# Differential attention: every second chunk of queries joins its two softmaxes before the value product

**Trace summary.** How to read it: one execution, slowest core, us unless ns; L and a number is a source line. 1 busy time by engine, 2 the same in 40 slices (tenths; PEclk the granted TensorE clock), 3 DMA queues, 4 the chain that set the end, 5 groups by cost and what they waited for, 6 DMA issues and landing times. The chain is left out here.

```text
span 5280.9 us, 68238 instructions
## 1 busy us (share of the span) xinstructions
PE 4956.4 (94%) x23980; PEld 3048.0 (58%) x23980; DVE 3436.4 (65%) x5185; ACT 2365.3 (45%) x5308; POOL 2889.6 (55%) x1512
## 2 busy tenths in 40 slices
PE   8899999999999999999999789799996898989799
PEld 4466666666666666666666344577774555555455
DVE  3478788888878888888888455455544444454484
ACT  3255555555555555555555322144442333333332
POOL 0089889898999889898888611166660000000000
PEclk9899999999999999999999888899998999999899
DMA  6611111111111112111110355612201000000101
GB/s 227 215 42 43 32 34 48 43 31 41 39 46 43 26 39 47 42 33 41 39 46 16 77 144 177 161 43 54 71 16 63 24 24 11 19 18 12 56 4 54
DMA packets 229621, 295.69 MB, mean 56 GB/s; under 512 B 83194, under 2 KB 212798, under 8 KB 221766
## 3 DMA queue, kind: packets, MB, share of 16 engines
q1 hardware_dynamic: 227832, 289.45, 19.8%
q10 hardware_dynamic: 1488, 2.40, 0.2%
HBM read 177.91 MB, written 113.87 MB: 55 GB/s over the span
## 5 line engine op out<-in xcount | busy, mean ns | idle before, releaser
L694 POOL TENSOR_TENSOR diff_run_pool<-diff_run_pool,diff_probs 128x768 f32<-128x768 f32 x1053 | 2094.0, 1989 | 231.0 <-ACT diff_probs L522 107.6
L598 DVE TENSOR_REDUCE diff_maxes<-diff_max 128x1 f32<-128x512 f32 (+1 forms) x2880 | 1618.9, 627 | 462.2 <-PE diff_max L424 462.1
L522 ACT ACTIVATE diff_probs<-diff_ring 128x384 f32<-128x384 f32 x3456 | 1388.8, 506 | 842.4 <-PE diff_ring L413 813.9
L449 PE MATMUL diff_out_ps<-diff_probs,diff_vs 128*64 128x384 f32 x6912 | 1242.3, 495 | 0.0
L424 PE MATMUL diff_max<-diff_ks,diff_qs 96*128 96x512 f32 (+1 forms) x2880 | 1161.1, 405 | 33.1 <-DMA diff_ks<-qk_hi 20.5
L413 PE MATMUL diff_ring<-diff_qs,diff_ks 97*128 97x384 f32 x3456 | 984.7, 339 | 1.4 <-ACT diff_qs L529 0.4
L424 PEld LDWEIGHTS diff_max<-diff_ks,diff_qs 96*128 96x128 f32 x2880 | 546.0, 190 | 424.8 <-issue 311.9
L449 PEld LDWEIGHTS diff_out_ps<-diff_probs,diff_vs 128*64 128x64 f32 x6912 | 445.2, 136 | 504.3 <-issue 312.0
L413 PEld LDWEIGHTS diff_ring<-diff_qs,diff_ks 97*128 97x128 f32 x3456 | 653.5, 189 | 96.0 <-ACT diff_probs L522 4.5
L2095 POOL MEMSET ffn_before<- 128x128 f32 x1 | 0.2, 205 | 969.0 <-POOLq L1514 969.0
L1348 DVE TENSOR_REDUCE causal_maxes<-causal_max 128x2 f32<-128x768 f32 (+2 forms) x252 | 219.8, 873 | 260.6 <-PE causal_max L1220 175.0
(11 more groups left out here) (237 smaller groups left out, 5924.0 us busy)
## 6 DMA issues: line engine op xcount, KB each, us to landing
qk_hi<-proj_hi SPq DMA_DIRECT2D x12, 1536.0 KB, 5.8
qk_lo<-proj_lo SPq DMA_DIRECT2D x12, 1536.0 KB, 9.6
diff_qs<-qk_hi SPq DMA_DIRECT2D x64, 288.0 KB, 4.4
o_rows<-diff_normed SPq DMA_DIRECT2D x96, 192.0 KB, 1.9
diff_recip<-row_factors SPq DMA_DIRECT2D x190, 96.0 KB, 2.8
diff_ks<-qk_hi SPq DMA_DIRECT2D x62, 288.0 KB, 6.0
v_rows<-proj_vst SPq DMA_DIRECT2D x12, 768.0 KB, 7.6
diff_qs<-qk_lo SPq DMA_DIRECT2D x32, 288.0 KB, 5.3
```

Source lines behind the costliest of these rows:

```text
L449: mm = pe.matmul(out_ps[VD * j:VD * (j + 1), 0:w], vs[n % 2][:, g, j, :], probs[g % PBUF][:, j, 0:w], start=g == 0, stop=g == STEPS - 1, t ...
L522: act.activation(probs[g % PBUF][:, j, 0:w], ring[at % BANKS][:, 0:w], ACT.Exp, scale=SCALE).then_inc(s_taken, 1)
L598: dve.tensor_reduce(maxes[q % 2][:, j, s:s + 1, h], max_ps[u % MAX_BANKS][:, 0:w], AX.X, ALU.max).then_inc(s_red, 1)
L694: pool.tensor_tensor(to[:, :, 0:w], acc[:, :, 0:w], probs[g % PBUF][:, :, 0:w], ALU.add).then_inc(s_accp, 1)
```

**Old kernel.**

| | us |
|---|---|
| median of 3 runs | 5287.49 (5284.23 to 5287.9) |
| span of the profiled execution | 5280.9 |
| TensorE matmul busy, whole span | 4956.4 (94%) |
| VectorE busy | 3436.4 (65%) |
| GpSimd busy | 2889.6 (55%) |
| ScalarE busy | 2365.3 (45%) |

**Task.**

```python
Q1, Q2 = Q[..., :hd], Q[..., hd:]
K1, K2 = K[..., :hd], K[..., hd:]
scale = hd ** (-0.5)
attn1 = softmax(einsum('bhnd,bhmd->bhnm', Q1, K1) * scale, axis=-1)
attn2 = softmax(einsum('bhnd,bhmd->bhnm', Q2, K2) * scale, axis=-1)
lam = (lam1 - lam2 + LAMBDA_INIT)[None, :, None, None]
out = einsum('bhnm,bhmd->bhnd', attn1 - lam * attn2, V)
```

**Change tried.** Chunks with odd number ("joint") are treated in another way; even ones ("plain") keep the old way. For a joint chunk VectorE reduces each first-pass piece to its negated maximum, and then ScalarE takes the exponential of the same piece in place, in PSUM, with its row sum (`accum_out`); the bank is free after that. The group sums are rescaled to the row's maximum and added, ScalarE takes their logarithm, and the second pass is shifted by -(max + log sum), so that its exponentials are already normalised. The shift of every chunk is now sent in two rounded rows instead of one, and both softmaxes' shifts go through one bank. The exponentials of the two softmaxes of a joint chunk are joined (p1 - lambda p2): two of three key tiles on GpSimd (a multiplication, then an addition), one on VectorE. The value product then takes one operand per key tile: two tiles side by side, and the third in two halves of the queries. Joint chunks have no row sums to add, invert or multiply in. Each batch of TensorE holds five pieces: two plain and three joint within a plain chunk, three plain and two joint within a joint one. The scale of 1/sqrt(32) moves into the projection of the queries.

```diff
+        n, m = (3, 2) if merged(q) else (2, 3)      # plain, joint pieces of a batch
...
 def max_of(u):                                       # TensorE
...
                     if u >= MAX_BANKS:
-                        pe.wait_ge(s_red, u - MAX_BANKS + 1)
+                        if merged(work[u - MAX_BANKS][0]):
+                            pe.wait_ge(s_part, joint_upto[u - MAX_BANKS + 1])
+                        else:
+                            pe.wait_ge(s_red, u - MAX_BANKS + 1)
...
 def pv_batch(e):
+                    if merged(q):
+                        done = merged_before(q) * BATCHES + b + 1
+                        pe.wait_ge(s_joinp, done * JOIN_POOL)
+                        pe.wait_ge(s_joind, done * JOIN_DVE)
+                        g = BATCH * b
+                        for i in range(2):
+                            pe.matmul(out_ps[VD * i:VD * (i + 1), 0:T], vs[n % 2][:, g + i, 0, :],
+                                      probs[(g + i) % PBUF][:, 0, :], start=b == 0, stop=False,
+                                      tile_position=(0, VD * i), skip_group_check=True)
+                        for i in range(2):
+                            part = slice(i * HALF, (i + 1) * HALF)
+                            mm = pe.matmul(out_ps[VD * i:VD * (i + 1), part], vs[n % 2][:, g + 2, 0, :],
+                                           probs[(g + 2) % PBUF][:, 0, part], start=False, stop=b == BATCHES - 1,
+                                           tile_position=(0, VD * i), skip_group_check=True)
+                        mm.then_inc(s_pv, 1)
+                        return
...
 def scores_and_units(e, us):
+                    early = (0, 2, 4, 5) if us and not merged(work[us[0]][0]) else (4, 5)
...
+                def part_sums(us):                   # ScalarE, after the exponentials of the next batch
+                    for u in us:
+                        q, j, s, h = work[u]
+                        if merged(q):
+                            act.wait_ge(s_red, u + 1)
+                            act.activation(max_ps[u % MAX_BANKS][:, 0:w], max_ps[u % MAX_BANKS][:, 0:w], ACT.Exp,
+                                           bias=group_neg[q % STATS][:, s, j, h:h + 1],
+                                           accum_out=group_sum[q % STATS][:, s, j, h:h + 1]).then_inc(s_part, 1)
+                def scale_groups(q):
+                    act.wait_ge(s_gap, merged_before(q) + 1)
+                    act.activation(group_scale[:], group_gap[:], ACT.Exp).then_inc(s_scale, 1)
+                def take_log(q):
+                    act.wait_ge(s_rsum, merged_before(q) + 1)
+                    act.activation(log_sum[:], row_sum[:], ACT.Ln).then_inc(s_log, 1)
...
+                def join(e):                         # VectorE, one key tile of three
+                        dve.scalar_tensor_tensor(out=probs[g % PBUF][:, 0, :], in0=probs[g % PBUF][:, 1, :],
+                                                 scalar=neg_lam[:, ...], in1=probs[g % PBUF][:, 0, :],
+                                                 op0=ALU.mult, op1=ALU.add).then_inc(s_joind, 1)
...
+                    if merged(q):                    # GpSimd, two key tiles of three
+                            pool.tensor_scalar(both[:, 1, :], both[:, 1, :], neg_lam[:, ...], None, ALU.mult
+                                               ).then_inc(s_mul, 1)
+                            pool.wait_ge(s_mul, scaled)
+                            pool.tensor_tensor(both[:, 0, :], both[:, 0, :], both[:, 1, :], ALU.add
+                                               ).then_inc(s_joinp, 1)
```

More of the change, by code:

```diff
@@ L257, in differential_attention, with merged, plain_before, merged_before @@
     add_after = {1: (1,), 3: (2,), 5: (3,)}
-    end_dve = on_dve[:-1] + [13, 14, 16, 17]
-    end_pool = [g for g in range(STEPS) if g not in end_dve]
-    end_after = {1: (1,), 3: (2,), 4: (3, 4), 5: (5, 6)}
     TOTAL = CHUNKS * BATCHES
-    END = CHUNKS - 1
-    def span(q):
-        return q % PER_HEAD * T, T
+    JOIN_DVE = 1
+    JOIN_POOL = BATCH - JOIN_DVE
+    def merged(q):
+        return q % 2 == 1
+    def plain_before(q):
+        return (q + 1) // 2
+    def merged_before(q):
+        return q // 2
     def queries(q):
-        x, w = span(q)
-        return slice(x, x + w)
+        x = q % PER_HEAD * T
+        return slice(x, x + T)
     def keys_of(h):
         return slice(h * FULL, min((h + 1) * FULL, N))
[L276 to L281, removed]
-    for e in range(TOTAL):
-        max_from.append(min(max_from[-1] + PER_BATCH, len(max_work)))
+    def units_of(kind):
+        return [(q, j, s, h) for q in range(CHUNKS) if merged(q) == kind for j in range(2) for s in range(SUB)
+                for h in range(GROUPS)]
+    plain, joint = units_of(False), units_of(True)
+    HEAD_START = 12
+    work = plain[:UNITS] + joint[:HEAD_START]
+    FIRST = len(work)
+    plain, joint = plain[UNITS:], joint[HEAD_START:]
+    unit_from = [FIRST]
+    for e in range(TOTAL):
+        q, b = divmod(e, BATCHES)
+        if e < 3:
+            n, m = 0, 6
+        elif e < 2 * BATCHES:
+            n, m = 4 + (e < 5), 2 + (e % 3 == 0)
+        else:
+            n, m = (3, 2) if merged(q) else (2, 3)
+        work += plain[:n] + joint[:m]
+        plain, joint = plain[n:], joint[m:]
+        unit_from.append(len(work))
+    assert not plain and not joint
+    last_unit = {unit[0]: u for u, unit in enumerate(work)}
+    for q in range(1, CHUNKS):
+        assert last_unit[q] < unit_from[(q - 1) * BATCHES + (3 if merged(q) else 4)]
+    joint_upto = [0]
+    for unit in work:
+        joint_upto.append(joint_upto[-1] + merged(unit[0]))
     slot = {}
-    for j in range(2):
-        slot["row", 0, j] = len(slot)
+    slot["row", 0] = len(slot)
     for e in range(-1, TOTAL):
@@ L294, in differential_attention @@
         if b == ROWS_AT and 0 <= q < CHUNKS - 1:
-            for j in range(2):
-                slot["row", q + 1, j] = len(slot)
-        if b == SUMS_AT and q > 0:
+            slot["row", q + 1] = len(slot)
+        if b == SUMS_AT and q > 0 and not merged(q - 1):
             slot["sum", q - 1] = len(slot)
-    slot["sum", CHUNKS - 1] = len(slot)
     with ExitStack() as ctx:
         sb, ps, sem, used = tools(nc, ctx, "diff", signals)
-        ks = [[sb(f"ks{i}{j}", [ROWS + 1, N], F32R) for j in range(2)] for i in range(2)]
-        qs = [[sb(f"qs{i}{j}", [ROWS + 1, N], F32R) for j in range(2)] for i in range(2)]
+        ks = [[sb(f"ks{i}{j}", [ROWS + SHIFTS, N], F32R) for j in range(2)] for i in range(2)]
@@ L305, in differential_attention @@
+        qs = [[sb(f"qs{i}{j}", [ROWS + SHIFTS, N], F32R) for j in range(2)] for i in range(2)]
         vs = [sb(f"vs{i}", [P, NT, 2, VD]) for i in range(2)]
[L306 to L315, removed]
+        probs = [sb(f"probs{i}", [P, 2, T]) for i in range(PBUF)]
+        run_pool, sum_pool, run_dve, sum_dve = (sb(n, [P, 2, T]) for n in ("run_pool", "sum_pool", "run_dve", "sum_dve"))
+        group_neg = [sb(f"group_neg{i}", [P, SUB, 2, GROUPS]) for i in range(STATS)]
@@ new lines, in differential_attention @@
+        group_sum = [sb(f"group_sum{i}", [P, SUB, 2, GROUPS]) for i in range(STATS)]
+        group_gap = sb("group_gap", [P, SUB, 2, GROUPS])
+        group_scale = sb("group_scale", [P, SUB, 2, GROUPS])
+        group_part = sb("group_part", [P, SUB, 2, GROUPS])
+        neg_max = sb("neg_max", [P, SUB, 2, 1])
+        row_sum = sb("row_sum", [P, SUB, 2])
+        log_sum = sb("log_sum", [P, SUB, 2])
+        shift = sb("shift", [P, SUB, 2])
+        shift_r = [sb(f"shift_r{i}", [P, SUB, 4, QUAD], F32R) for i in range(SHIFT_BUF)]
@@ L316, in differential_attention @@
+        out_sb = sb("out", [P, T])
+        sums_sb = sb("sums", [P, HALF])
+        compact = sb("compact", [P, 2 * SUB])
+        compact_inv = sb("compact_inv", [P, 2 * SUB])
+        recip = sb("recip", [P, T])
+        normed = [sb(f"normed{i}", [P, T]) for i in range(2)]
         ones = sb("ones", [P, VD])
@@ L427, in rows @@
                 def rows(q):
[L428 to L435, removed]
+                    pe.wait_ge(s_shift, q + 1)
+                    bank = free(slot["row", q])
+                    for s in range(SUB):
+                        mm = pe.matmul(bank[:, s * P:(s + 1) * P],
+                                       shift_r[q % SHIFT_BUF][:, s, :, :].rearrange("p a c -> p (a c)"), ident_r[:],
+                                       start=True, stop=True)
+                    mm.then_inc(s_ring, 1)
                 def pv_batch(e):
                     q, b = divmod(e, BATCHES)
-                    n, w = q // PER_HEAD, span(q)[1]
+                    n = q // PER_HEAD
                     if b == 0:
@@ L489, in scores_and_maxes @@
                         max_of(u)
-                for u in range(FIRST_MAXES):
+                for u in range(FIRST):
                     max_of(u)
@@ L502, in _ @@
                     pv_batch(e)
```

(87 more changed lines are left out.)

232 lines of the change are left out of this document (121 added, 111 removed).

**After the run.** The edit cost 4.3% of the run time.

The changed kernel takes 5514.83 us (median of 4 runs, 5505.41 to 5516.03) against 5287.69 us for the kernel before on the same chip: a ratio of 1.0426, 95% interval 1.0411 to 1.0441. It is slower by 227 us. The profiled execution spans 5512.4 us.

A forecast was written before the change was run, and what follows sets the result against it. ScalarE was to bound a pair of chunks near 52 us, plus some 2 us of mutual waits: 54 us against about 58.3. Over 48 pairs about 190 us less: 5105 us, range 4970 to 5260 us.

The forecast's parts named there:

- GpSimd's join: Joint chunks: joining a key tile on GpSimd costs about 1.0 + 0.45 us, 3 us a batch, which fits.
- some small steps: VectorE swaps three wide additions and a normalisation for six joins and these: about 46 us a pair, as now (47).
- The length of a pair of chunks before the change: Steady state of the differential attention: 81 chunks pass, a pair takes about 58.3 us, set by TensorE.
- TensorE's saving: Halved joint value product saves about 6.3 us a pair, sums and shift rows roughly 1.5: TensorE needs about 50 us.
- ScalarE near 52 us a pair: Joint and first-pass exponentials, shift rows, copies and logarithm: ScalarE needs about 52 us a pair and bounds it.
- The way to the slower side: Joint pieces hold three banks; TensorE loses 0.45 us at 30 pieces: pair 61.5 us, about 5445 us; slower 0.16.

**Why the prediction was wrong: two costs that its sum took for small.**

The prediction was 5105 us, a gain; the kernel got slower, to 5515 us from 5288 us.

**The main cause** of the slower time is GpSimd's multiplication by -lambda in the joint chunks. With that one instruction left out and all else as changed, the kernel took 5298.7 us instead of 5514.8: 216 of the 227 us lost. The second cause is VectorE's small two-operand instructions on the row statistics. With them alone left out the kernel took 5358.7 us, 156 us less; with both left out 5080.8 us, 3.9% below the kernel before. So each was enough by itself to keep the kernel from being faster.

The two sit in the main in different chunks. TensorE took 28.4 us a chunk before. After the change it took 27.8 us for a joint chunk, and 24.6 with the multiplication left out; for a plain chunk 33.3 us, and 28.9 with the small instructions left out. (Each edit moved the other kind of chunk by less than 1 us: the plain one to 32.5, the joint one to 28.7.) The multiplication took away what the joint chunks were to gain, and the small instructions made the plain chunks longer than they had been.

- **GpSimd's join: the step that failed.** The prediction put the join of a key tile on GpSimd, a multiplication and an addition, at "about 1.0 + 0.45 us", 3 us a batch, which is below the 4.4 us of a batch. The addition took 1.0 us as forecast. The multiplication by a scalar from each partition took 1.24 us (median of 576; 1.39 on average, since some took up to 2.34), about three times the 0.45 us that was scaled down from a plain copy of 768 elements in 825 ns. A copy was no measure for it. With the gap between the two instructions a tile cost 2.3 us and a batch 4.6 us, and that became the length of the median joint batch on TensorE (4.62 us).
- **VectorE's "some small steps": the second step that failed.** The prediction gave them no price and set VectorE's total at 46 us a pair, as before. The total came near: 47.9 us (1645 us busy in 2100, at 61.2 us a pair) against 46.0 before. What failed was to look at the total alone. The subtraction that makes the second rounded row of a shift took 1.04 us on average, the one of the logarithm 1.36 us, the product of group sums 0.90 us and the gaps 0.49 us: 2 x 1.04 + 1.36 + 0.90 + 0.49 = 4.8 us a pair (count, busy us, mean ns over the whole execution of the changed kernel):

```profile
L697 DVE TENSOR_TENSOR diff_shift_r<-diff_shift,diff_shift_r 128x6 fp32r<-128x6 f32 x96 | 99.4, 1036 | 3.3
...
L713 DVE TENSOR_TENSOR diff_shift<-diff_neg_max,diff_log_sum 128x6 f32<-128x6 f32 x48 | 65.3, 1360 | 1.0 <-ACT diff_log_sum L593 1.0
...
L708 DVE TENSOR_TENSOR diff_group_part<-diff_group_scale,diff_group_sum 128x30 f32<-128x30 f32 x48 | 43.0, 896 | 0.8 <-ACT diff_group_scale L589 0.8
...
L702 DVE TENSOR_TENSOR diff_group_gap<-diff_neg_max,diff_group_neg 128x30 f32<-128x30 f32 x48 | 23.5, 490 | 1.7
```

They stand in front of maxima for which TensorE waits. The fourth batch of the plain chunk, into which the logarithm's subtraction and a second row fall, took 7.9 us (median) and 4.7 with both costs left out. What makes these instructions long is GpSimd: with all joins moved to VectorE the same subtraction on 6 elements took 0.17 us where GpSimd was idle and 1.74 us where it added (its additions last 1.8 us), and one-input roundings and reductions of the same rows stayed at 0.17 to 0.18 us. In the changed kernel each of the 48 subtractions of the logarithm began while GpSimd was at an instruction, and each ended 0.02 to 0.03 us after that instruction did. The Trainium skill, page "SBUF — State Buffer", section "Who interferes with whom", states that a VectorE instruction with two inputs in SBUF contends with a GpSimd instruction that reads SBUF; its section "SBUF: two separate sides" adds that whichever starts first keeps the shared ports for its whole instruction while the other is blocked. By that rule such an instruction costs what is left of GpSimd's addition, and the traces agree, with the 0.17 and 1.74 us above.

- **The length of a pair of chunks before the change, "about 58.3 us": too long.** The prediction counted 81 chunks in a stretch of 2360 us; they pass in 2300. 2662 exponentials in 2100 us make 56.8 us. That alone shifts the forecast by 1.5 x 48 = 72 us towards a greater gain than its other terms bore out.
- **TensorE's saving: right for the batch, smaller for the pair.** The prediction halved the value product of a joint batch, 2.1 us. From its first matmul to the next batch's it takes 1.12 us (1505.74 to 1506.86). Over a pair TensorE was to go from 58.3 to about 50 us. It was busy 56.5 us a pair before and 50.9 us with both costs left out, so the end came out near and the saving was 5.6 us rather than 7.8.
- **ScalarE near 52 us a pair, the bound by the prediction: right, but hidden.** A 512-wide exponential with its sum goes at 0.66 us (1529.95, 1530.61 and 1531.27 us in the timeline, with a separate read of the sum of 0.25 us partly beneath it), within the estimate of 0.6 to 0.7 us. With both other costs left out a pair took 52.1 us with ScalarE busy 97%. In the changed kernel itself the width of its first-pass exponentials did not matter: cut to 32 columns they left the time at 5513.0 us.
- **The way to the slower side, maximum pieces that hold their banks until ScalarE is done, at 61.5 us a pair and about 5445 us.** The direction came true, the mechanism did not: shorter exponentials on these pieces left the time as it was, and with both other costs left out TensorE waited longer for these banks than in the changed kernel (183.2 us in 2100, against 139.1) and the kernel was faster than before. Its sum does not come out either, as 50 us and 30 x 0.45 us make 63.5 us; that the pair measured 61.2 us is a coincidence.

The two costs together are worth 434 us, 62 us more than one by one (216 + 156). The granted clock goes the same way: between 600 and 2700 us it is 0.94 in the changed kernel, 0.95 without the multiplication, 0.98 without the small instructions, 1.00 without both. At the lower of its two levels, 1.2 GHz (0.50), TensorE's work stretches. After 1.97 us in which it was busy for 0.40 and waited 1.57 for GpSimd, four matmuls of the value product took 1.55 us in place of 0.87 (below, after the two lines of the timeline: three stretches with the busy times of PE, PEld, DVE, ACT and POOL, then the clock):

```profile
1501.13 0.87 PE L497 MATMUL diff_out_ps<-diff_probs,diff_vs 128*64 128x384 f32 x4 [0.61 <-POOL diff_probs L807]
...
1511.07 1.55 PE L497 MATMUL diff_out_ps<-diff_probs,diff_vs 128*64 128x384 f32 x4 [1.57 <-POOL diff_probs L807]
```
```profile
1509.10:1511.07 1.97, 0.40 (x3) 0.01 (x2) 1.12 (x3) 1.97 (x7) 1.89 (x3) 0.96 0.88 200
1511.07:1513.18 2.11, 2.11 (x8) 0.77 (x8) 0.00 (x0) 0.33 (x2) 1.97 (x2) 0.50 0.01 3
...
1535.87:1539.27 3.40, 3.36 (x19) 1.67 (x19) 2.06 (x4) 2.42 (x6) 2.82 (x2) 1.00 0.00 0
```

Not every stall brings it down: in the last stretch, right after TensorE's wait of 2.25 us for VectorE, it stayed at 1.00. That the clock makes up the whole 62 us was not tested.

A faithful version that avoids both costs (lambda folded into the exponent, the statistics in one-input form) was not tried; the 5080.8 us are of a kernel that leaves that work out.

**What to carry to other kernels.**

When work moves to an engine with room, take its price from a row of the same operation in the same form on that engine, and set it against the length of a batch: here a term of 0.45 us that came out at 1.24 made the join longer than the batch. Count small instructions by who else holds what they need, not by their elements: beside a busy GpSimd, a two-input VectorE instruction on 6 elements took up to 1.75 us, and everything queued behind it stood too. An engine's total of busy time does not show this. And measure the length of a period by counting instructions in a fixed stretch, before any difference is multiplied by the number of periods.

**What the runs showed of the hardware that was not expected.**

In the changed kernel, with joined softmaxes in every second chunk, a multiplication of 128 x 384 by a scalar of each partition took 1.24 us on GpSimd, longer than the addition of two such tiles (1.00 us):

```profile
L803 POOL TENSOR_SCALAR diff_probs<-diff_probs,diff_neg_lam x410: 1234/1242/2338, 619.6 to 2699.7; 128x384 f32<-128x384 f32 x137
```
```profile
L807 POOL TENSOR_TENSOR diff_probs<-diff_probs x409: 990/1000/1627, 620.9 to 2698.8; 128x384 f32<-128x384 f32 x137
```

(The numbers are the shortest, the median and the longest in ns.) The Trainium skill, page "GPSIMD Engine Reference", section "4.1 Engine selection", calls one-input work on GpSimd "roughly line-rate" and two-input work about twice as slow as on VectorE. The trace does not agree for this form: the one-input instruction is the slower of the two, and VectorE did the same operation on 128 x 1152, three times the elements, in 0.78 us (median of 16). The measurement decides. Whether the per-partition scalar is the reason was not tested.

VectorE's subtraction of two inputs on 6 elements took between 0.17 and 1.75 us (shortest, median, longest over the whole execution); with all joins moved to VectorE it took 0.17 us beside an idle GpSimd and 1.74 us beside a working one:

```profile
L697 DVE TENSOR_TENSOR diff_shift_r<-diff_shift,diff_shift_r x96: 170/1276/1749, 258.1 to 3178.7; 128x6 fp32r<-128x6 f32 x96
```

GpSimd's instructions stretch as well. Of its 576 multiplications 102 took over 1.4 us, up to 2.34. During 94 of these VectorE ran two instructions with two inputs, its join and an addition or multiplication behind it; during the 474 shorter ones that happened twice.
